# First experts: blocks that mix the units of all eight experts, and one gate pattern for a group of tiles

### What is the reference?

```python
x = x + gnn0(layernorm(x), adj)
t = layernorm(x)                                # 2048 rows of 128
probs = softmax(t @ router_w.T)                 # 8 experts
rw, re = top_k(probs, 2);  rw = rw / rw.sum(-1)
combine = zeros(N, 8);  combine[rows, re] = rw
out = t
for e in range(8):
    h = gelu(t @ w1[e] + b1[e])                 # 128 hidden units per expert
    out = out + combine[:, e:e+1] * (h @ w2[e] + b2[e])
x = x + out
x = x + gnn1(layernorm(x), adj)
x = x + ffn1(layernorm(x))                      # experts of 256 units
```

### What was edited?

The hidden units of all experts are dealt into eight new blocks. Block k holds 16 units of every expert: partition 16 e + j of it is unit 8 j + k of expert e. The first product reads its weights from the same tile with a step of eight f16 elements; the bias and the second weights are laid out in that order by eight loads each. Because every block has the same expert on the same partition, one pattern of gates serves all eight blocks of a group, so `pick` has 128 columns and `spread_pe` runs once for each group. First products are issued three blocks ahead of the second ones.

```diff
+UNITS = D // EXPERTS
+        w1a_units = w1a[:, :, :, :].rearrange("p s e (j m) -> p s (e j) m", j=UNITS)
-        pick = sb("pick", [TALL, EXPERTS, P], f16)
+        pick = sb("pick", [TALL, P], f16)
         def rows_act(act, i, b):
-            held(act, (terms_turned, i + 1), (spread, EXPERTS * (i - 1)), (mixed_in, EXPERTS * (i - 2) + 1))
+            held(act, (terms_turned, i + 1), (spread, i - 1), (mixed_in, EXPERTS * (i - 2) + 1))
         def hidden_pe(pe, i, g, e):
-                mm = pe.matmul(bank[b][:, :], w1a[:, s, e, :], turned_x(pre, i, g)[:, t, :], start=n == 0, stop=n == 2)
+                mm = pe.matmul(bank[b][:, :], w1a_units[:, s, :, e], turned_x(pre, i, g)[:, t, :], start=n == 0, stop=n == 2)
-        def spread_pe(pe, g, e):
-            m = EXPERTS * g + e
-            held(pe, (rows_copied, g + 1), (weighed, m - 1))
-            pe.matmul(bank[SPREAD_BANKS[e % 2]][:, :], pick[:, e, :], gate_rows[:, g % 2, :], start=True, stop=True)\
+        def spread_pe(pe, g):
+            held(pe, (rows_copied, g + 1), (weighed, EXPERTS * (g - 1)))
+            pe.matmul(bank[SPREAD_BANKS[g % 2]][:, :], pick[:, :], gate_rows[:, g % 2, :], start=True, stop=True)\
               .then_inc(spread, 1)
         def weigh_dve(dve, g, e):
-            held(dve, (fired, m + 1), (spread, m + 1))
-            dve.tensor_tensor(hid[e % H_RING], hid[e % H_RING], bank[SPREAD_BANKS[e % 2]][:, :], ALU.mult)\
+            held(dve, (fired, m + 1), (spread, g + 1))
+            dve.tensor_tensor(hid[e % H_RING], hid[e % H_RING], bank[SPREAD_BANKS[g % 2]][:, :], ALU.mult)\
-            spread_pe(pe, 0, 0)
-            spread_pe(pe, 0, 1)
+            spread_pe(pe, 0)
-        AHEAD = 2
+        AHEAD = 3
-                if e + 2 < EXPERTS:
-                    spread_pe(pe, g, e + 2)
-                elif e + 1 >= EXPERTS and g < LAST:
-                    spread_pe(pe, g + 1, e + 1 - EXPERTS)
+                if e + 1 == EXPERTS and g < LAST:
+                    spread_pe(pe, g + 1)
+                    for k in range(EXPERTS):
+                        sp.dma_start(b1a[UNITS * k:UNITS * (k + 1), :],
+                                     a["b1a"][:, k:k + 1].rearrange("(j m) o -> j (m o)", j=UNITS),
+                                     allow_slow_non_contiguous=True).then_inc(rest_loaded, 16)
-                    sp.dma_start(w2a[:, :, :], a["w2a"]).then_inc(w2a_loaded, 16)
+                    for k in range(EXPERTS):
+                        sp.dma_start(w2a[UNITS * k:UNITS * (k + 1), :, :],
+                                     a["w2a"][:, k, :].rearrange("(j m) d -> j m d", j=UNITS)).then_inc(w2a_loaded, 16)
-                    gp.tensor_copy(pick[:, :, :], pick_row[:, :].unsqueeze(2).broadcast_to([TALL, EXPERTS, P]))\
+                    gp.tensor_copy(pick[:, :].rearrange("t (e j) -> t e j", j=UNITS),
+                                   pick_row[:, :].unsqueeze(2).broadcast_to([TALL, EXPERTS, UNITS]))\
```

More of the change, by code:

```diff
@@ L751, in rows_act @@
         def rows_act(act, i, b):
-            held(act, (terms_turned, i + 1), (spread, EXPERTS * (i - 1)), (mixed_in, EXPERTS * (i - 2) + 1))
+            held(act, (terms_turned, i + 1), (spread, i - 1), (mixed_in, EXPERTS * (i - 2) + 1))
             act.activation(gate_rows[:, i % 2, :], terms_bank(b), ACT.Copy).then_inc(rows_copied, 1)
         def b2_split_act(act):
-            held(act, (rest_loaded, 160))
+            held(act, (rest_loaded, 160 + 16 * (EXPERTS - 1)))
             act.activation(b2_split[:, :], b2a[:, :], ACT.Copy).then_inc(b2_hi, 1)
@@ L842, in mix_pe @@
             if e == 0:
-                held(pe, (rows_copied, g + 1), (b2_lo, 1), (w2a_loaded, 16), (out_added, g - 1))
+                held(pe, (rows_copied, g + 1), (b2_lo, 1), (w2a_loaded, 16 * EXPERTS), (out_added, g - 1))
                 pe.matmul(out_bank[:, :], b2_split[:, :], gate_rows[:, g % 2, :], start=True, stop=False)
@@ L876, in w_a_pe @@
             pe.wait_ge(g_loaded, 64)
-            pe.wait_ge(rest_loaded, 160)
+            pe.wait_ge(rest_loaded, 160 + 16 * (EXPERTS - 1))
             pe.matmul(bank[6][:, 0:2], wT, acol[:, :], start=True, stop=True).then_inc(w_a_ready, 1)
@@ L1642, in _ @@
                 if n == 6:
-                    for dst, name in ((b1a[:, :], "b1a"), (b1b[:, :], "b1b"), (b2b[:, :], "b2b"), (acol[:, :], "acol")):
+                    for dst, name in ((b1b[:, :], "b1b"), (b2b[:, :], "b2b"), (acol[:, :], "acol")):
                         sp.dma_start(dst, a[name]).then_inc(rest_loaded, 16)
+                    for k in range(EXPERTS):
+                        sp.dma_start(b1a[UNITS * k:UNITS * (k + 1), :],
+                                     a["b1a"][:, k:k + 1].rearrange("(j m) o -> j (m o)", j=UNITS),
+                                     allow_slow_non_contiguous=True).then_inc(rest_loaded, 16)
                     sp.wait_ge(terms_made, 2)
```

### What does the profiler show before the change?

One profiled execution on the slowest core, in us unless ns is written; L12 is line 12 of the kernel. 1 busy time (PEld: TensorE's weight loads), 2 busy tenths in 40 slices (PEclk: granted clock), 3 DMA queues, 4 the chain that ended last, 5 costly groups with the idle time before them and its releaser, 6 DMA issues.

```text
span 252.1 us, 4884 instructions; the slowest of 8 cores (251.3 to 252.1 us)
## 1 busy us (share of the span) xinstructions
PE 232.6 (92%) x1577; PEld 159.0 (63%) x1577; DVE 196.3 (78%) x620; ACT 154.1 (61%) x268; POOL 125.8 (50%) x179
## 2 busy tenths in 40 slices
PE   1889789999999998999998899999999989799896
PEld 1646457776777776777886654454554525598695
DVE  0988999888989899998977638968479687765544
ACT  2364776567777676877657865634745736873451
POOL 2799999766577799777001251262752360210200
PEclk9999999999999999999999999999999999999999
DMA  6894665464333444590000000000000000000000
GB/s 160 261 278 168 222 218 179 164 248 173 116 134 104 163 155 166 191 308 5 3 0 0 4 0 0 0 3 0 3 3 0 1 0 3 1 0 3 0 3 21
DMA packets 6830, 21.79 MB, mean 86 GB/s; under 512 B 1515, under 2 KB 4246, under 8 KB 4502
## 3 DMA queue, kind: packets, MB, share of 16 engines
q1 hardware_dynamic: 6512, 21.22, 25.4%
q10 hardware_dynamic: 294, 0.26, 0.5%
HBM read 21.35 MB, written 0.13 MB: 85 GB/s over the span
## 4 chain that ended last, share of the span: by engine, by line
PE 65%; DVE 11%; POOL 9%; issue 6%; ACT 6%; DMA 2%; DVEq 0%; POOLq 0%; ACTq 0%
PE bank L571 15%; PE bank L487 10%; PE bank L531 10%; PE bank L846 8%; PE bank L815 5%; POOL mask_own L462 4%; PE bank L1517 3%; PE bank L1605 3%; DVE z L508 3%; PE bank L1580 2%; DMA x<-in_x 2%; PE bank L829 2%; DVE pT L544 2%; ACT z L520 2%; POOL first_rstd L295 2%
## 5 line engine op out<-in xcount | busy, mean ns | idle before, releaser
L462 POOL TENSOR_SCALAR mask_slot<-slotA 128x256 bf16<-128x256 int32 x56 | 65.8, 1175 | 19.9 <-DVE mx L508 16.8
L549 ACT ACTIVATE pT<-bank 128x512 f16<-128x512 f32 x64 | 38.0, 598 | 30.3 <-PE bank L531 30.0
L571 PE MATMUL bank<-pT,v 128*128 128x256 f16 x384 | 51.4, 273 | 0.0
L544 DVE TENSOR_TENSOR pT<-bank,pT 128x512 f16<-128x512 f32 x64 | 42.9, 686 | 9.2 <-ACT pT L549 8.2
L487 PE MATMUL bank<-xT,tT 128*128 128x512 f16 x192 | 44.1, 379 | 0.5 <-DVE tT L400 0.5
L531 PE MATMUL bank<-ident,z 128*128 128x128 f32 x256 | 38.4, 274 | 4.5 <-DVE pT L544 3.7
L571 PEld LDWEIGHTS bank<-pT,v 128*128 128x128 f16 x384 | 37.5, 98 | 3.8
L531 PEld LDWEIGHTS bank<-ident,z 128*128 128x128 f32 x256 | 29.7, 140 | 10.5 <-issue 5.6
L508 DVE CUSTOM_DVE_ANT_0 z<-bank,mask_slot 128x512 f32<-128x512 f32 x56 | 35.2, 685 | 0.6
L846 PE MATMUL bank<-hid_ring,w2a 128*128 128x512 f32 x64 | 33.7, 610 | 0.8 <-DVE hid_ring L836 0.6
L822 ACT ACTIVATE hid_ring<-bank,b1a 128x512 f32<-128x512 f32 x32 | 21.9, 688 | 17.5 <-PE bank L815 17.1
(11 more groups left out here) (224 smaller groups left out, 364.5 us busy)
## 6 DMA issues: line engine op xcount, KB each, us to landing
slotA<-in_adj SPq DMA_DIRECT2D x16, 1024.0 KB, 6.3
x<-in_x SPq DMA_DIRECT2D x4, 256.0 KB, 5.6
w1b_raw<-in_w1b SPq DMA_DIRECT2D x1, 1024.0 KB, 10.3
w2b<-in_w2b SPq DMA_DIRECT2D x1, 1024.0 KB, 12.4
raw<-in_w1a SPq DMA_DIRECT2D x1, 512.0 KB, 7.8
w2a<-in_w2a SPq DMA_DIRECT2D x1, 512.0 KB, 7.2
raw<-in_wqkv ACTq DMA_DIRECT2D x1, 192.0 KB, 4.5
raw<-in_wa SPq DMA_DIRECT2D x1, 64.0 KB, 5.4
```

What stands on the lines that cost most here:

```text
L462: return eng.tensor_scalar(mask_of(n)[:, cols], adj_slot[:, n % ADJ_RING, cols], 0.0, MASKED, ALU.is_le, ALU.mult)
L544: eng.tensor_tensor(pT16[:, u // 2, keys, 1, rows], src, pT16[:, u // 2, keys, 0, rows], ALU.subtract).then_inc(A.s[f"spilled{q % 2}"], 1)
L549: eng.activation(pT16[:, u // 2, keys, 0, rows], src, ACT.Copy).then_inc(A.s["spilled_hi"], 1)
L571: mm = pe.matmul(bank[6 + w][:, 0:PAIR * P], v16[:, j, s, :], pT16[:, w, j, t, :], start=j == 0 and n == 0, stop=j == TILES - 1 and n == 2)
```

### What were the times without the change?

| | before |
|---|---|
| time, median of 3 runs | 253.84 us (253.49 to 253.96) |
| profiled execution: its own time | 253.87 us |
| its span, slowest of the 8 cores | 252.1 us (all: 251.3 to 252.1 us) |
| granted TensorE clock, all cores | 1.0 (one core 0.999) |
| busy: TensorE, VectorE, ScalarE, GpSimd | 232.6, 196.3, 154.1, 125.8 us |
| 147.0 to 163.5 us (first group): TensorE, VectorE, ScalarE busy | 16.11, 13.20, 11.05 us |
| 163.5 to 181.5 us (second group) | 17.88, 13.17, 9.33 us |
| 181.5 to 197.5 us (third group) | 15.88, 12.87, 8.97 us |
| 197.5 to 215.0 us (fourth group) | 16.41, 12.12, 9.89 us |
| copy that makes `pick` on GpSimd, at 25.7 us | 1.04 us |

### Did it help?

The edit hardly moved the run time (+0.36%).

The kernel with the change takes 254.79 us (median, 254.35 to 255.17) against 253.84 us: ratio 1.0036, 95% interval 1.0022 to 1.005. It is slower by 0.9 us where 3.6 us less was forecast.

What follows compares the result with a forecast made beforehand. TensorE was taken to bound the first experts, about 147 to 215 us. 6.2 - 0.6 - 0.6 - 0.9 gave about 4 us, taken as 3.6: 250.2 us, 8 in 10 between 247.8 and 254.2.

Steps and rivals of the forecast that it cites:

- 28 slots of 0.22 us: First experts, TensorE: one spread per group of four tiles instead of eight removes 28 of 32 matmuls, 6.2 us of slots.
- VectorE between the gate steps in group 1: Around 153 us VectorE weighs one block with gate steps between two weighings; shorter slots there become waits, some 0.6 us.
- the gate chain of the next group: Turn, copy, split and gate product run beside one expert's slots; three group crossings give back about 0.2 us each.
- GpSimd's rows in group 4: In the last group TensorE already waits 0.72 us for normalized rows; the four spreads ahead give nothing, 0.9 us.
- First products three ahead: First experts: each activation gets one more slot, which may save part of waits such as the 0.37 us.
- The finer loads: Loads lying in the attention, where adjacency has slack; counted as 0.
- The strongest way to a slower kernel: First product's stepped weight loads at four times 98 ns would show 11 us, about 261 us; slower by over 0.2%: 0.19.

### Why was the prediction wrong?

The main cause of the slower kernel is what no term of the prediction held: TensorE's shorter program moved a 16 KB fetch of its instructions from about 240 us to the final stores. On three of eight cores of the profiled execution ScalarE's store then took 2.9 to 3.6 instead of 1.6 us, and the slowest core sets the time. With 52 wait instructions put where TensorE idles, nothing else changed, the fetch came at 242 us, all stores took 1.6 us, and the kernel took 253.86 instead of 254.79 us: 0.93 us, as much as the whole measured difference. That the excess goes with the place of the fetch is shown, and that the fetch lies beside the slow stores of the profiled execution. In one of the six executions of the changed kernel no core's span was over 251.6 us and the time was still 254.35 us; there the excess lay behind the last instruction. Three cores of the profiled execution had the fetch there, but whether a fetch so late costs time was not tried, nor why it came before the stores on two cores and late on six. The Trainium skill ("DMA: Bandwidth & Descriptors", Queues, rings and completion order) says that a DMA engine takes turns between its queues and drains a whole packet of one before it turns to the next. The slow stores beside one fetch of 16 KB would agree with that, if the fetch is one such packet; no run shows the queues of a single engine.

That leaves the question why 28 matmuls less gave nothing to set against it. The forecast's sum had a net gain of about 4 us, taken as 3.6. Its steps, one by one:

1. *28 slots of 0.22 us, 6.2 us, of which 2.1 us are lost to waits.* The count and the slot were right and the loss was mis-sized: 4.4 us were lost. With the 28 matmuls put back the stretch of the experts (the first layer's, from the first to the last second product) grew by only 1.8 us, 0.18, 0.76, 0.78 and 0.07 us in the four groups. That the last group gives next to nothing was forecast rightly. The forecast had named the places (VectorE between the gate steps in group 1, the gate chain of the next group, GpSimd's rows in group 4) but priced each as one wait of 0.2 to 0.9 us. TensorE was the chain, yet VectorE ran only a little behind it: 13.2 of 16.5 us busy in the first group. TensorE's wait for VectorE's weighing went from 5.6 us with the spreads to 9.2 us without, so 3.6 us of the slots turned into that one wait. That a faster VectorE would release the slots is inferred from this and wasn't tried.

2. *First products three ahead may save part of the waits.* Wrong in sign. With two ahead again and all else kept, the first group took 14.92 instead of 16.45 us and the kernel 1.5 us less; the other groups did not change by more than 0.01 us. In the first group the third block ahead puts an activation with a table load of 1.28 us in front of the copy that the next group's gates start from, and VectorE waits 3.48 instead of 1.95 us for it. Nor did the program's bank limit move: with two banks a first product still waits for the activation two blocks earlier.

3. *The finer loads count 0.* Right for the span, not for the time. With one load each instead of eight the kernel took 0.4 us less, and the part of the time that lies beyond the slowest span fell from 2.12 to 1.79 us. What happens there is open.

4. *The strongest way to a slower kernel is the weight load with a step*, 11 us if a load takes four times as long, nothing if it doubles. The load went from 98 to 146 ns, less than the 216 ns slot of a matmul, and cost nothing. Weights read without a step left the stretch at 66.15 against 66.20 us. The Trainium skill ("SBUF — State Buffer", Door 1: The DMA port swizzle) says that a stride which puts each element on a new 16-byte line pays a penalty; eight f16 elements are 16 bytes, and 146 against 98 ns agrees. The same place names eight bf16 elements as how far a stride is free; at a step of eight f16 elements, which are as wide, the load here was not. It sets no time here.

Together: 253.84 - 1.8 (spreads) + 1.5 (three ahead) + 0.9 (late fetch) + 0.4 (finer loads) = 254.8 us, where 254.79 was measured. The terms of the spreads and of three ahead do not hang on each other: with two ahead in both kernels the stretch fell from 66.48 to 64.68 us, again 1.8. What stays open is the fourth group, 0.15 us longer than before: it was so without the step (15.30 us) and with two ahead (15.29 us), and longer still with the matmuls put back (15.37 us). With two ahead and the fetch early, the 253.86 us would become about 252.4 us; that is an estimate from these numbers, and no run tried it.

### What carries over to other kernels?

A chain that runs through one engine tells what sets the time now, not what sets it once that engine has less to do: before slots are counted as gain, add up the next engine's queue in its program order, group by group. Here, with VectorE busy for 80% of the first group before, 1.8 of 6.2 us were gained. Issuing a stage further ahead moves its work in front of everything else in the consumers' queues; look at what is overtaken there, and at one-off costs such as a table load. And when all milestones of a trace are earlier or equal but the time is not, look at the spans of all cores and at the last transfers.

### What did the runs show of the hardware?

52 wait instructions more in TensorE's program, placed where it idles, moved the time by 0.93 us, through the place of its last instruction fetch: that packet of 16 KB took 0.9 to 1.5 us, and ScalarE's store of 64 KB beside it 2.9 to 3.6 us instead of 1.6. Wait instructions of TensorE on a condition that already held took 0.106 us each; 84 of them at the start made the kernel 3.4 us longer than 52 did in idle gaps (257.26 against 253.86 us).
